# First two heads of a four-layer kernel: x in halves, scan inputs from one product, two host constants, a polynomial over four slots

### What is the reference?

```python
def _L0_xattn_ref(x, context, Wq, Wk, Wv, Wo, gq, gk):   # x is layer-normed before
    ...
    q = rmsnorm(q, gq)
    k = rmsnorm(k, gk)
    scores = jnp.einsum('bqhd,bkhd->bhqk', q, k) * scale
    attn = jax.nn.softmax(scores, axis=-1)
    out = jnp.einsum('bhqk,bkhd->bqhd', attn, v)
    ...
    return out @ Wo

# layer 3, hidden_states is ctx_1024; the first lines of the scan
x = jnp.einsum('bld,ed->bel', hidden_states, in_proj_w)
xc = jax.lax.conv_general_dilated(x, conv_w, ...)          # 4 taps, per channel
x = silu(xc + conv_b[None, :, None])
x_dbl = jnp.einsum('bdl,ed->bel', x, x_proj_w)
dt_low, Bm, Cm = jnp.split(x_dbl, [dt_rank, dt_rank + d_state], axis=1)   # 8, 16, 16 rows
dt = jnp.einsum('brl,dr->bdl', dt_low, dt_proj_w)
dt = jax.nn.softplus(dt + dt_proj_b[None, :, None])
A = -jnp.exp(A_log)
# then, per step and state: state = state * exp(d * A) + (d * u) * b;  y = state . c
```

### What was edited?

- x is loaded in two halves, the first ahead of everything; the small scan weights are issued from the scalar engine; gq and gk no longer stand in front of the first norm.
- TensorE transposes the first half between the key projection and the scan's input projection, transposes the keys ahead of the query projection, and sums the query squares in slot 0.
- The low dt rows and the three copies of the B and C rows come from one weight of 104 columns, in two PSUM banks, copied to SBUF once by the scalar engine; the vector engine splits B and C in slot 0 instead of slot 3, reading SBUF.
- dt with its bias is written by the vector engine in slot 1 (before: scalar engine, slots 1 and 2), the absolute value is a bit mask there; the softplus tables run in slot 2, the square in slot 3, and the polynomial is spread over slots 4 to 7. The product du goes from GpSimd to the vector engine in slot 7.
- A SiLU of one element is put ahead of the first copies on the scalar engine. In the vector engine's slot, the scan step stands after the score maximum and the sum of the probabilities.
- The selector and the shift table are stored by the host as pairs of bf16 and loaded, instead of being expanded by the scalar engine (slot 2) and by GpSimd (layer 2).

```diff
+XPR = 3 * 2 * NST + DTR
...
-        bcr = tC(T)[0:96, :]
-        sel0 = tC(2 * NST)[0:96, :]
+        xp = tC(T)[0:XPR, :]
+        bcr, dtl = xp[0:96, :], xp[96:XPR, :]
...
-        xpT = sb("xpT", [P, 2, DTR + 3 * 2 * NST])
-        dtwT = sb("dtwT", [DTR, DIM])
+        xpT = sb("xpT", [P, 2, XPR])
+        dtwT = sb("dtwT", [XPR, DIM])[96:XPR]
...
-        dtl = q_low[0:DTR].rearrange("p t h d -> p (t h d)")
...
+            x_tiles = a["x"].rearrange("(t p) d -> p t d", p=P)
+            sp.dma_start(X[:, 0:TPH, :], x_tiles[:, 0:TPH, :]).then_inc(ld_x, 16)
             sp.dma_start(ctxT[:, :], a["ctxT"]).then_inc(ld_ctx, 16)
-            sp.dma_start(inwT[:], a["inwT"]).then_inc(ld_ctx, 16)
+            sp.dma_start(ident[:, :], a["ident"]).then_inc(ld_xb, 16)
             load_head(0, 0)
-            sp.dma_start(X[:, :, :], a["x"].rearrange("(t p) d -> p t d", p=P)).then_inc(ld_x, 16)
-            sp.dma_start(ident[:, :], a["ident"]).then_inc(ld_c, 16)
+            sp.dma_start(X[:, TPH:, :], x_tiles[:, TPH:, :]).then_inc(ld_xb, 16)
+            sp.dma_start(inwT[:], a["inwT"]).then_inc(ld_xb, 16)
             sp.dma_start(gq[:, :], a["gq"]).then_inc(ld_c, 16)
             sp.dma_start(gk[:, :], a["gk"]).then_inc(ld_c, 16)
-            for tile, name in ((convw, "convw"), (convb, "convb"), (dtwT, "dtwT"), (dtb, "dtb"), (A3, "A_log"), (D3, "D")):
-                sp.dma_start(tile[:], a[name]).then_inc(ld_s, 16)
             load_head(1, 1)
             sp.dma_start(ctxN, a["ctxN"]).then_inc(ld_n, 16)
-            sp.dma_start(xpT[:, :, 0:DTR], a["xpT"][:, :, 0:DTR]).then_inc(ld_s, 16)
-            for r in range(3):
-                at = DTR + r * 2 * NST
-                sp.dma_start(xpT[:, :, at:at + 2 * NST], a["xpT"][:, :, DTR:]).then_inc(ld_s, 16)
-            sp.dma_start(sel0, a["sel"]).then_inc(ld_s, 16)
+            sp.dma_start(regD[0:96, 0:NST * P], a["sel"]).then_inc(sel_set, 16)
...
+            sp.wait_ge(kv2_mm, B)
+            sp.dma_start(regC[0:STK, 0:H2 * S // 2], a["shift"]).then_inc(shift_set, 16)
...
+            pool.wait_ge(dt_used, 1)
...
-            pool.wait_ge(dt_done, 1)
-            pool.tensor_tensor(du3[:, :, :, :], dt3[:, :, :, :], u3[:, :, :, :], ALU.mult).then_inc(du_done, 1)
...
-            pool.wait_ge(kv2_mm, B)
-            pool.wait_ge(stk_done, B + 1)
-            pool.tensor_tensor(shiftw, shift0[:, 0:H2].unsqueeze(2).to_broadcast([STK, H2, S]),
-                               shift0[:, H2:].unsqueeze(1).to_broadcast([STK, H2, S]), ALU.mult).then_inc(shift_set, 1)
...
+            act.dma_start(xpT[:, :, 96:], a["xpT"][:, :, 0:DTR]).then_inc(ld_s, 16)
+            for i in range(3):
+                act.dma_start(xpT[:, :, i * 2 * NST:(i + 1) * 2 * NST], a["xpT"][:, :, DTR:]).then_inc(ld_s, 16)
             act.wait_ge(const_set, 4)
-            for c in range(2):
-                for b2 in range(2):
-                    act.wait_ge(in_mm, 2 * c + b2 + 1)
-                    act.copy(xpad[:, c, 2 * b2:2 * b2 + 2, TAPS - 1:], bank(4 + 2 * c + b2).rearrange("p (b l) -> p b l", b=2)).then_inc(in_evac, 1)
+            act.activation(nb1[:, 0, 0:1], log2[:, 0:1], ACT.Silu)
+
+            def scan_in():
...
+            def scan_values(c):
+
+                act.wait_ge(conv_done, c + 1)
+                act.activation(u3[:, c, :, :], prod[:, c, :, :], ACT.Silu, bias=convb[:, c:c + 1]).then_inc(u_done, 1)
+
             def scan_prepare(s):
 
                 if s == 0:
                     for i in range(2):
                         act.wait_ge(xp_mm, i + 1)
-                        act.copy(dtl[:, i * 512:(i + 1) * 512], bank(SSM_BANK)[0:DTR, :]).then_inc(dtl_done, 1)
-                elif s <= 2:
-                    c = s - 1
-                    for i in range(2):
-                        act.wait_ge(dt_mm, 2 * c + i + 1)
-                        act.activation(dt3[:, c, 2 * i:2 * i + 2, :], bank(SSM_BANK).rearrange("p (b l) -> p b l", b=2),
-                                       ACT.Identity, bias=dtb[:, c:c + 1]).then_inc(dt_used, 1)
-                    if s == 2:
-                        act.copy(sel[:, :, :], sel0.unsqueeze(2).to_broadcast([96, 2 * NST, P])).then_inc(sel_set, 1)
-                elif s == 3:
-                    act.wait_ge(dt_used, 4)
-                    act.activation(sp_y[:, :, :, :], dt3[:, :, :, :], ACT.Abs).then_inc(acc_, 1)
-                    act.wait_ge(acc_, 1)
-
+                        act.copy(xp[:, i * 512:(i + 1) * 512], bank(SSM_BANK - i)[0:XPR, :]).then_inc(dtl_done, 1)
...
+                elif s == 2:
+                    act.wait_ge(sp_abs, 1)
                     act.activation(sp_r[:, :, :, :], sp_y[:, :, :, :], ACT.Sigmoid, bias=log2[:, 0:1]).then_inc(sp_e, 1)
                     act.activation(sp_y[:, :, :, :], sp_y[:, :, :, :], ACT.Exp, scale=-1.0).then_inc(sp_e, 1)
                     act.activation(A3[:, :, :], A3[:, :, :], ACT.Exp).then_inc(sp_e, 1)
+                elif s == 3:
+                    act.wait_ge(sp_z, 1)
+                    act.activation(sp_w[:, :, :, :], sp_y[:, :, :, :], ACT.Square, scale=0.5).then_inc(sp_w_done, 1)
+                elif s == 4:
 
                     act.wait_ge(bc_done, 2)
                     for i, name in enumerate(("wg0", "wu0", "wd0")):
                         act.dma_start(raw0[:, i * FF * KD:(i + 1) * FF * KD], a[name]).then_inc(ld_raw, 16)
-                elif s == 4:
-                    act.wait_ge(sp_z, 1)
-                    act.activation(sp_w[:, :, :, :], sp_y[:, :, :, :], ACT.Square, scale=0.5).then_inc(sp_w_done, 1)
...
             key_squares(0)
-            for j in range(2):
-                ln_out(j)
+            ln_out(0)
+            scan_in()
+            ln_out(1)
+            key_out(0, 0)
+            act.wait_ge(ld_s, 16 * 10)
+            scan_values(0)
             query_out(0, 0, QRY0)
-            key_out(0, 0)
             query_squares(QRY0)
-            act.wait_ge(ld_s, 16 * 11)
-            for c in range(2):
-                act.wait_ge(conv_done, c + 1)
-                act.activation(u3[:, c, :, :], prod[:, c, :, :], ACT.Silu, bias=convb[:, c:c + 1]).then_inc(u_done, 1)
+            scan_values(1)
...
+            def constants():
+
+                dve.wait_ge(ld_xb, 48)
+                dve.tensor_copy(identb[:, :], ident[:, :]).then_inc(identb_set, 1)
+                dve.wait_ge(ld_c, 32)
+                link(dve.tensor_tensor(gqk[:, :], gq[:, :], gk[:, :], ALU.mult))
+                link(dve.tensor_scalar(gqk[:, :], gqk[:, :], float(D0) ** -0.5, None, ALU.mult))
...
+            def scan_rows():
+
+                for i in range(2):
+                    dve.wait_ge(dtl_done, i + 1)
+                    cols = slice(i * 512, (i + 1) * 512)
+                    link(dve.tensor_copy(bc3[:, cols], bcr[:, cols]))
...
-
-                if s == 3:
-                    for i in range(2):
-                        dve.wait_ge(xp_mm, 2 + i + 1)
-                        cols = slice(i * 512, (i + 1) * 512)
-                        src = bank(SSM_BANK)[0:96, :]
-                        link(dve.tensor_copy(bc3[:, cols], src))
-                        link(dve.tensor_tensor(bcr[:, cols], src, bc3[:, cols], ALU.subtract))
-                        dve.tensor_copy(bc3[32:64, cols], bcr[32:64, cols])
-                        link(dve.tensor_copy(bc3[64:96, cols], bcr[64:96, cols]))
-                        link(dve.tensor_tensor(bcr[64:96, cols], bcr[64:96, cols], bc3[64:96, cols], ALU.subtract))
-                        dve.tensor_copy(bc3[64:96, cols], bcr[64:96, cols]).then_inc(bc_done, 1)
-                elif s == 4:
+                if s == 0:
+                    scan_rows()
+                elif s == 1:
+                    for k in range(4):
+                        i, c = divmod(k, 2)
+                        dve.wait_ge(dt_mm, k + 1)
+                        last = dve.tensor_scalar(dt3[:, c, 2 * i:2 * i + 2, :], bank(SSM_BANK - c).rearrange("p (b l) -> p b l", b=2),
+                                                 dtb[:, c:c + 1], None, ALU.add)
+                        last.then_inc(dt_used, 1)
+                    dve.wait_ge(dt_used, 4)
+                    dve.tensor_scalar(flat(sp_y).bitcast(I32), flat(dt3).bitcast(I32), 0x7FFFFFFF, None, ALU.bitwise_and).then_inc(sp_abs, 1)
+                elif s == 3:
                     dve.wait_ge(sp_e, 3)
                     dve.tensor_scalar(A3[:, :, :], A3[:, :, :], -1.0, None, ALU.mult).then_inc(An_done, 1)
                     dve.tensor_tensor(flat(sp_y), flat(sp_y), flat(sp_r), ALU.mult).then_inc(sp_z, 1)
-                elif s == 5:
+                elif s == 4:
                     dve.wait_ge(sp_w_done, 1)
                     link(dve.tensor_scalar(flat(sp_s), flat(sp_w), ATANH[4], None, ALU.mult))
-                    for k in (3, 2, 1):
+                    link(dve.scalar_tensor_tensor(flat(sp_s), flat(sp_s), ATANH[3], flat(sp_w), ALU.add, ALU.mult))
```

(165 more changed lines are left out.)

4 lines of the change are left out of this document (removed).

### What does the profiler show before the change?

The page is one execution under the profiler, slowest core; times in us unless marked ns, Lnnn a source line. Parts: engine busy times, 40 slices in busy tenths (PEclk is TensorE's granted clock), DMA queues, the critical chain, the costliest instruction groups (busy, mean ns, idle before and its releaser), DMA issues.

```text
span 969.0 us, 13309 instructions
## 1 busy us (share of the span) xinstructions
PE 864.1 (89%) x4462; PEld 612.3 (63%) x4466; DVE 642.9 (66%) x1236; ACT 537.1 (55%) x1015; POOL 396.3 (41%) x336
## 2 busy tenths in 40 slices
PE   4697699999999999987888998787788899999998
PEld 3355587877777777763534654577677775454746
DVE  4337689898999999868566445656888762443211
ACT  2378587777787787886323454535677761112110
POOL 1211568787778787657446514311000000600000
PEclk8799799999999999999999999989799999999999
DMA  4003000000000100110030200000000003000000
GB/s 133 7 11 147 17 18 17 16 16 16 16 16 17 31 19 1 49 45 1 1 113 1 88 1 0 1 1 1 1 1 2 1 1 138 1 1 1 17 5 22
DMA packets 12572, 24.00 MB, mean 25 GB/s; under 512 B 4376, under 2 KB 8208, under 8 KB 11376
## 3 DMA queue, kind: packets, MB, share of 16 engines
q1 hardware_dynamic: 12096, 20.27, 6.6%
q10 hardware_dynamic: 432, 3.15, 0.8%
HBM read 22.37 MB, written 1.05 MB: 24 GB/s over the span
## 4 chain that ended last, share of the span: by engine, by line
PE 35%; DVE 10%; ACT 5%; POOL 3%; issue 3%; DMA 0%; ACTq 0%; DVEq 0%; POOLq 0%
PE PS L2539 12%; PE PS L2551 7%; PE PS L2722 4%; PE PS L2326 1%; DVE max_groups L1945 1%; PE PS L2456 1%; POOL regA L677 1%; PE PS L2706 1%; PE PS L2707 1%; PE PS L2060 1%; PE PS L2686 1%; PE PS L2399 1%; PE PS L2491 1%; PE PS L2352 1%; PE PS L2508 1%
## 5 line engine op out<-in xcount | busy, mean ns | idle before, releaser
L598 POOL TENSOR_TENSOR X<-X,xn 128x512 f32<-128x512 f32 x62 | 104.8, 1691 | 69.5 <-ACT xn L888 68.4
L557 POOL TENSOR_SCALAR veps<-mv 128x4 f32<-128x4 f32 (+1 forms) x20 | 5.9, 294 | 275.3 <-DVE mv L1338 273.2
L1422 DVE TENSOR_SCALAR_CACHE_REDUCE regA<-PS,nrq 128x256 bf16<-128x256 f32 x128 | 56.0, 474 | 37.7 <-PE PS L2135 35.9
L591 POOL TENSOR_TENSOR y<-y,regB 128x1024 f32<-128x1024 f32 x32 | 75.6, 2365 | 9.4 <-DVE regB L1456 9.3
L1445 DVE TENSOR_TENSOR_SCAN regB<-regB 128x1024 f32<-128x1024 f32 x30 | 78.6, 2621 | 1.1 <-POOL regA L677 1.0
L912 ACT ACTIVATE regA<-PS,nb,rq 128x256 f32<-128x256 f32 x128 | 72.2, 577 | 10.6 <-DVE regA L1422 9.8
L2722 PE MATMUL PS<-regA 128*128 128x128 f32 x512 | 73.7, 290 | 1.8 <-ACT regA L1280 1.7
L2157 PE MATMUL PS<-regA 128*128 128x256 f32 x256 | 67.0, 384 | 7.3 <-DVE qss L1409 7.2
L2722 PEld LDWEIGHTS PS<-regA 128*128 128x128 f32 x512 | 67.3, 204 | 5.1 <-ACT regA L1280 3.9
L2166 PE MATMUL PS<-regA 128*128 128x256 f32 x256 | 66.6, 383 | 0.0
L2135 PE MATMUL PS<-regA 128*128 128x256 f32 x256 | 66.4, 382 | 0.0
(11 more groups left out here) (318 smaller groups left out, 2050.0 us busy)
## 6 DMA issues: line engine op xcount, KB each, us to landing
regA<-in_W SPq DMA_DIRECT2D x16, 384.0 KB, 3.1
regB<-in_wg SPq DMA_DIRECT2D x2, 1024.0 KB, 6.5
regB<-in_wu SPq DMA_DIRECT2D x2, 1024.0 KB, 8.2
X<-in_x SPq DMA_DIRECT2D x1, 1024.0 KB, 7.7
regC<-in_wg ACTq DMA_DIRECT2D x1, 1024.0 KB, 5.9
regC<-in_wu ACTq DMA_DIRECT2D x1, 1024.0 KB, 8.0
regC<-in_wd ACTq DMA_DIRECT2D x1, 1024.0 KB, 11.1
regB<-in_wd SPq DMA_DIRECT2D x1, 1024.0 KB, 4.8
```

Source lines behind the costliest of these rows:

```text
L591: pool.tensor_tensor(halves(y3, i), halves(y3, i), halves(prod, i), ALU.add).then_inc(y_done, 1)
L598: pool.tensor_tensor(xt, xt, part, ALU.add).then_inc(x0_add, 1)
L1422: ins = dve.tensor_scalar(spill[:, i, q, :], bank(S_BANK + i)[:, q * S:(q + 1) * S], nrq[par][:, t:t + 1], None, ALU.mult, ALU.min, accum_ ...
```

### How long did it take before?

| what | value |
|---|---|
| median of 3 runs | 969.33 us (968.55 to 970.68) |
| profiled execution, its own time | 970.81 us |
| its span | 969.0 us |
| mean granted TensorE clock | 0.967 of full |
| TensorE busy | 864.1 us (89%) |
| VectorE busy | 642.9 us (66%) |
| ScalarE busy | 537.1 us (55%) |
| GpSimd busy | 396.3 us (41%) |

### What did the forecast say?

Up to 112 us the kernel was taken to be bound by waits, not TensorE's work, with all later work bound as before. The sum was 969.3 - 14 - 12 = 943 us, range 935 to 953.

### What happened to the run time?

Change in run time: -2.6%.

The changed kernel takes 944.39 us (median of 4 runs, 943.18 to 948.24) against 970.0 us (4 runs) of the kernel before: ratio 0.9736, 95% interval 0.9712 to 0.9761, 25.6 us less. The forecast was 943 us. In the profiled execution (943.18 us, span 941.4 us) VectorE is busy 648.2 us instead of 642.9, ScalarE 527.7 instead of 537.1, GpSimd 389.9 instead of 396.3, and the mean granted clock is 0.98 instead of 0.967.

A forecast was written before the change was run, and what follows sets the result against it.

The forecast's parts named there:

- The earlier product: Opening of the first head: the scan input product starts near 28 us instead of 41.62, 14 us saved.
- The two parts of this term: Opening, vector engine: the second norm ends about 5 us earlier, and the 9.03 us wait for the query product goes.
- The shorter first pair: Seven slots from 51.5 us: about 48 us instead of 60.0, 12 us saved; the steady pace would give 37.
- Which slots would stay long: Seven slots from 51.5 us: slots 2, 5 and 7 still carry tables, two polynomial steps and dt with du.
- The shift table's move: Layer 2: the move takes 7.02 us off GpSimd, counted as nothing.
- The rival: Eight slots: scan steps and late query sums stall TensorE over 3.5 us more each, lower clock, 973 us; slower: chance 0.03.

### Why was the prediction right, and where its parts were off?

The kernel became 25.6 us faster (970.0 to 944.39 us) because TensorE spends less of the first two heads waiting for VectorE and ScalarE. Up to the first broadcast of a scan state, where the third and fourth heads' own work begins, the trace is 25.96 us shorter (111.68 to 85.72 us), and about equal behind it. Two causes share this: the scan's first product starts at 28.17 us instead of 41.62, and from there to the broadcast it takes 57.55 us instead of 70.06. A slot is the time of one head and batch, from one score maximum to the next; the first two heads are eight slots, 0 to 7, and called the first pair.

- **The earlier product, forecast 14 us, measured 13.45 us.** With only the part ahead of the first slot changed, the kernel took 959.47 us. The two parts of this term were also named rightly. The second half's norm was to end about 5 us earlier: it ends at 16.01 us instead of 20.60. The vector engine was to stop waiting for the query product between the two convolution channels: its wait for that product went from 9.03 to 0.59 us. With the query sums put back between the channels the kernel took 952.68 us and the product started 6.4 us later. The wait between the channels was 6.79 us there and not 9.03, so about a quarter of it had gone by the earlier query projection and not by the order. With x in one piece the kernel took 950.54 us, and the product started 5.5 us later.
- **The shorter first pair, forecast 12 us, measured 12.51 us from the product on, and this match is luck.** The forecast counted it from 51.5 us, over the seven slots behind the first. There it is only 9.7 us (59.9 us to 50.2 us, from the scores of slot 1 to the broadcast, where 60 to 48 was forecast). The other 2.8 us came in slot 0, which the sum had left out: the single product of 104 rows stands for two 8-row products with a copy between them, so slot 1's scores come 7.35 us behind the product's start instead of 10.15. Two errors of 2 to 3 us cancel.
- **Which slots would stay long was partly wrong.** Slots 2, 5 and 7 were named as the long ones. Slots 0, 1, 3 and 7 take 12.6, 7.5, 10.0 and 9.5 us; slots 2, 5 and 6 take 5.2, 5.5 and 4.5 us, about the steady 5.3 that later heads need. What fills slot 0 is the split of B and C, 6.4 us of vector instructions ahead of slot 1's maximum. Moving it to slot 2 changed nothing (944.85 us): slot 1 came 5.6 us sooner, and the next head's key norm and query sums, now behind the split, held TensorE up for 6.60 us in slot 3. What is long in slot 3 are the tables, which ScalarE begins only at the end of slot 2: table load, sigmoid, table load and exponential from 52.98 to 59.5 us, and behind them the copy of slot 2's transposed probabilities and slot 3's exponentials.
- **The polynomial's place is the largest item that was measured alone.** With four steps in one slot again the kernel took 953.01 us, 9.2 us more, and slots 5 and 6 took 17.0 us, as in the kernel before, against 10.0 us when spread. The arithmetic is the same. Behind those four steps stood the next score maximum and the next head's key norm and query sums, which TensorE needs: its wait for the query sums rose from 2.77 to 5.82 us.
- **The shift table's move was counted as nothing, which held.** GpSimd's product ended 18.7 us before the table's first use, and there both kernels wait 1.2 us for ScalarE. The selector's expansion on ScalarE (3.59 us, in slot 2) was part of the work removed from the pair. What it, the copies taken off ScalarE, the earlier tables and the SiLU of one element are each worth was not measured.
- **The rival, a stall of over 3.5 us more in every slot and 973 us, did not come.** The score maximum stands first in its slot in both kernels, so a scan step delays only that of the next slot; with 2.3 to 4.6 us of scan work on the vector engine in slots 4, 5 and 6, and none in slot 2, that delay is hidden. One new wait of this kind exists: TensorE waits 2.9 us in slot 1 for the first dt copy, behind the split.

The sum had no term for TensorE's clock, and the clock moves single items by up to 2 us. A wait can cost twice here: once as idle time, and again when the granted clock is at the lower of its two levels, 1.2 instead of 2.4 GHz, for the matmuls behind it. After a wait of 0.78 us the product of 104 rows takes 3.65 us at a granted clock of 1.00 of full; after waits of 5.20 and 6.15 us it takes 5.64 and 5.40 us at a mean of 0.65 and 0.67. Each wait of 5 us and more in the first pair of these traces had the lower clock behind it; of the waits near 3 us some had and some had not, the same 3.42 us wait once a query product of 1.98 us and once of 3.60. The Trainium skill (TensorE: Matmul & The Clock Gate, section "What's actually happening") says that a gate sets the array's clock by how busy the engine has recently been; these rows agree. This may be why the halves of the change gave more together than alone: the part ahead of the first slot brought the broadcast forward by 10.8 us, the pair by 10.9 us, and both by 26.0 us. 2.0 us of the surplus is the product behind the 5.20 us wait, and 1.6 us the query product behind the 3.42 us wait, where the wait was the same and only the clock differed. In the times the surplus is 0.40 points, about 3.9 us, and not clear of the spread.

### What carries over to other kernels?

In this pipeline, whose every slot passes through an in-order engine, a long side computation cost by its largest piece in one slot and not by its total: the same polynomial steps made two slots take 17.0 us with four of them in one slot, and 10.0 us once spread over four slots. Before moving a piece out of a long slot, look at what stands behind it in the new one; the split of B and C gained nothing by its move. A prologue is worth reading for waits that end on work of another branch, here the query sums between two convolution channels: changing the order alone was worth 7.6 us. A removed wait can also give back the time that the matmuls behind it would run at the lower clock, here 1.75 to 2.0 us behind waits of 5 to 6 us.
